# Token routing, local steps: scores as four products in 64x64 tiles of the array

## The chip, the cores and the metric

One core of one Trainium2 chip runs the whole program. The metric is the device time of one execution in microseconds (us). Engines are named as in the profile: PE is TensorE (matrix products; PEld is its weight load), DVE is VectorE, ACT is ScalarE, POOL is GpSimd, SP starts most DMAs. Everything is float32. A float32 product shows in the profile as two passes, each with its own weight load.

## What is computed

The program is a chain of eight layers on `x` (2 sequences of 512 tokens, 128 wide), each with a residual. The change lies in the fourth, `_L1_ffn_ref`, whose local part is a windowed attention over 16 heads of 64, windows of 64 tokens, each window looking at itself and at the one before:

```python
def local_mha(x, ln_g, ln_b, w_qkv, w_lo):
    ...
    q = q * cos + rotate_half(q) * sin
    k = k * cos + rotate_half(k) * sin
    nw = n // W                                   # W = 64
    ...
    bq = win(q)
    bk = look_around(win(k))                      # previous window and own: 128 keys
    bv = look_around(win(v))
    allow = (kpos[:, None, :] >= 0) & (kpos[:, None, :] <= qpos[:, :, None]) & (qpos[:, :, None] - kpos[:, None, :] <= W)
    sim = jnp.einsum('bhnqd,bhnkd->bhnqk', bq, bk) * DIM_HEAD ** (-0.5)
    sim = jnp.where(allow[None, None], sim, NEG)
    attn = jax.nn.softmax(sim, axis=-1)
    out = jnp.einsum('bhnqk,bhnkd->bhnqd', attn, bv)
    ...
    return out @ w_lo.T
```

Beside it a router (`coor_descent`, 20 iterations, then a top-k of 128) picks queries and keys for a second, routed attention; its results are scattered back and added to the local output.

## The kernel before

Layer 4 runs as a list of *steps*. A local step is one window of one sequence for one pair of heads; a *unit* is one pair of heads, 16 steps (2 sequences of 8 windows); there are 8 local units (`LOCAL_UNITS`), 128 local steps, and after them the routed units.

Each step passes through a pipeline of items: `score` (PE: queries against keys into PSUM), `best` (DVE, L1672: adds the band mask, keeps the maximum), then on ACT the exponential with its sum (L2143), `sum` (DVE's reciprocal L1690, POOL's normalisation L2375), `turn` (PE transposes, L1029), `turned` (ACT copies them out, L2155 or L2158), `value` (PE: tokens against probabilities), `mix` (ACT copies the product to `mixed`, L2175), and at the end of a unit `out` (PE: 8 passes of 512 columns with the folded value and output weights). In between run the pieces of the next unit: `proj` (PE, two products of 256 columns for a quarter of the unit's queries or keys), `read` (DVE, L1656: multiplies by cosine and sine out of PSUM into one of two buffers `ropes`), `add` (POOL: adds the two halves and writes queries, L2360, or keys, L2364).

The order of the items is written out by `l1f_schedule()`: one list, which every engine walks in order and from which it takes its own items. The list goes by *blocks* of two steps. In the block of step i stand, in this order: `mix` of i-10, `turned` of i-8, `sum` of i-4, `best` of i-2, `score` of i, `turn` of i-6, the works of step i, `value` of i-8, `out` where a unit has ended, the works of step i+1. Works are the pieces above and, on DVE and ACT, the iterations of the descent (`cd`, `cd_exp`: DVE L1612 to L1619, ACT L2196 and L2198) and the rounds of the top-k (L1633, L1646). They run from step 4 to about step 105 of the 128. At the beginning of the last local unit PE transposes the chosen places (`chosen`), DVE makes one-hot matrices of them (`chosen_v`, its last four instructions are L1763), PE turns these (`turn_q`), DVE copies them (`turn_qv`, L1773), and PE gathers the routed queries (`gather_q`).

A local score is one product of the full array: the queries of two heads stand block-diagonally in `qbd`, 128 columns per window, with zeros beside them, so that one product with 128 partitions of keys (two heads of 64) gives both heads' scores one above the other. Therefore POOL clears `qbd` once (L2342, two memsets, then a wait on `zero`), and writes a query piece with two instructions of 64 partitions, each followed by a wait for its end (`link`), while a key piece is one instruction of 128 partitions. Scores lie in two banks of PSUM, 4 and 5, the two steps of a pair in one bank, and pairs alternate between the banks; `score(i)` waits for the `best` of i-4 and i-3.

## Time and profile before

| | us |
|---|---|
| median of 3 runs | 794.65 |
| lowest and highest | 792.76, 798.98 |
| the profiled execution | 799.49 |
| its span on the core | 797.7 |
| PE busy | 692.6 |
| DVE busy | 415.8 |
| ACT busy | 379.6 |
| POOL busy | 328.9 |

The profile is of one execution; its rows are in microseconds from the start of the span. An instruction's duration covers its whole way through the engine, so consecutive instructions overlap, and what a stream of them costs is read from the distance of their starts. The local part of layer 4 begins with the first score at 272.5 us; the output products of its units begin at 307.7, 329.9, 351.9, 372.4, 392.5, 413.1 and 437.2 us.

### The profile page before, as it was taken

How to read it: one execution, taken by the hardware profiler on the slowest of the kernel's cores; microseconds unless marked ns; L12 is line 12 of the kernel's file. 1: busy time of each engine (PE TensorE's matmuls, PEld its weight loads, DVE VectorE, ACT ScalarE, POOL GpSimd, SP SyncE). 2: the span in 40 equal slices, each digit the busy share in tenths (PEclk: the TensorE clock that was granted, in tenths of full speed). 3: DMA queues.
4: the chain of work that ended last, by engine and by line, in shares of the span. 5: the costliest groups of instructions: out<-in, count | busy, mean ns of one | idle time of the engine just before them, and what ended most of it. 6: DMA issues, size and time to landing. Idle time of an engine off the chain costs nothing.

```text
span 797.7 us, 13286 instructions
## 1 busy us (share of the span) xinstructions
PE 692.6 (87%) x4349; PEld 509.9 (64%) x4349; DVE 415.8 (52%) x1218; ACT 379.6 (48%) x1150; POOL 328.9 (41%) x519
## 2 busy tenths in 40 slices
PE   6998899988897789999998899999999878766882
PEld 3654344445464668778887689899899634366772
DVE  3662979866525577778886233534434243361112
ACT  3464444445543456765555344444445434523551
POOL 0000234310001388888887146767566200005761
PEclk9698999997999899999999889999999979967996
DMA  9900112100000000000000000000000000026883
GB/s 383 402 24 1 54 50 56 53 1 1 2 1 1 1 2 1 1 2 1 1 1 2 1 1 2 1 2 1 1 1 2 0 1 0 2 77 213 253 244 119
DMA packets 11171, 39.15 MB, mean 49 GB/s; under 512 B 2032, under 2 KB 4088, under 8 KB 10464
## 3 DMA queue, kind: packets, MB, share of 16 engines
q1 hardware_dynamic: 9632, 35.29, 12.4%
q0 software_dynamic: 1472, 3.02, 1.4%
q8 instruction: 35, 0.57, 0.3%
q14 instruction: 32, 0.26, 0.1%
HBM read 34.93 MB, written 3.38 MB: 48 GB/s over the span
## 4 chain that ended last, share of the span: by engine, by line
PE 68%; DVE 11%; POOL 7%; ACT 6%; issue 5%; DMA 3%; SPq 0%; DVEq 0%; POOLq 0%; ACTq 0%
PE ps L714 60%; PE ps L1029 3%; PE ps L817 3%; POOL arena L2360 2%; POOL arena L2375 2%; DMA arena<-token_rows,index 1%; ACT ln L2026 1%; ACT ln L2027 1%; DVE arena L1458 1%; DVE small L1457 1%; POOL ln L2375 1%; POOL arena L2364 1%; ACT arena L2057 1%; ACT arena L2143 1%; DMA z<-in_x 1%
## 5 line engine op out<-in xcount | busy, mean ns | idle before, releaser
L714 PE MATMUL ps<-arena 128*128 128x128 f32 (+7 forms) x980 | 130.9, 346 | 26.2 <-DVE arena L1977 8.2
L714 PEld LDWEIGHTS ps<-arena 128*128 128x128 f32 (+5 forms) x980 | 101.8, 184 | 51.0 <-DVE arena L1458 12.4
L2375 POOL TENSOR_SCALAR arena<-arena,small 128x128 f32<-128x128 f32 (+1 forms) x160 | 92.3, 588 | 65.2 <-DVE small L1690 62.8
L714 PE MATMUL ps<-arena,w_1f 128*128 128x128 f32 (+3 forms) x416 | 91.3, 354 | 1.3 <-ACT arena L2177 1.0
L2336 POOL TENSOR_TENSOR arena<-arena 128x512 f32<-128x512 f32 x18 | 28.8, 1600 | 136.1 <-DVE arena L1539 136.1
L714 PEld LDWEIGHTS ps<-arena,w_1f 128*128 128x128 f32 (+1 forms) x416 | 64.4, 191 | 17.3 <-issue 12.1
L714 PE MATMUL ps<-y,shared_w 128*128 128x512 f32 x148 | 68.9, 609 | 1.9 <-DVE arena L1511 1.3
L714 PE MATMUL ps<-y,w_1f 128*128 128x256 f32 x256 | 67.8, 392 | 2.0 <-DVE ln L1656 2.0
L2409 POOL DMA_INDIRECT arena<-token_rows,index x23 | 22.4, 974 | 98.0 <-issue 98.0
L1656 DVE TENSOR_TENSOR ln<-ps,const 128x512 f32<-128x512 f32 x64 | 44.0, 687 | 31.2 <-PE ps L714 16.0
L2375 POOL TENSOR_SCALAR ln<-ln,small 128x128 f32<-128x128 f32 (+1 forms) x80 | 46.5, 592 | 25.9 <-DVE small L1690 24.5
L2360 POOL TENSOR_TENSOR arena<-ln 64x256 f32<-64x256 f32 x64 | 47.1, 736 | 15.8 <-DVE ln L1656 13.0
L714 PEld LDWEIGHTS ps<-y,shared_w 128*128 128x128 f32 x148 | 28.5, 196 | 38.1 <-issue 34.8
L714 PEld LDWEIGHTS ps<-y,w_1f 128*128 128x128 f32 x256 | 45.9, 197 | 9.9 <-DVE ln L1656 3.2
L2143 ACT ACTIVATE arena<-w_1x,small 128x128 f32<-128x128 f32 (+1 forms) x86 | 33.2, 389 | 34.0 <-DVE small L1672 33.9
L2296 ACT ACTIVATE arena<-ps,arena 128x128 f32<-128x128 f32 x92 | 26.2, 368 | 43.9 <-PE ps L714 43.9
L2177 ACT ACTIVATE arena<-ps 128x256 f32<-128x256 f32 x48 | 18.4, 384 | 51.5 <-PE ps L714 51.4
L2175 ACT ACTIVATE arena<-ps 128x256 f32<-128x256 f32 x64 | 24.0, 374 | 34.9 <-PE ps L714 34.8
L2342 POOL MEMSET arena<- 128x2048 f32 x2 | 3.5, 1804 | 88.4 <-DVE y L1405 88.4
L1457 DVE TENSOR_REDUCE small<-ps 128x8 f32<-128x616 f32 x32 | 25.4, 793 | 25.1 <-PE ps L714 25.1
L714 PE MATMUL ps<-shared_w,arena 128*128 128x128 f32 (+1 forms) x224 | 35.9, 284 | 1.2 <-ACT arena L2143 0.8
L1029 PE MATMUL ps<-const,arena 128*128 128x128 f32 (+1 forms) x160 | 33.2, 290 | 3.9 <-ACT arena L2158 1.3
(325 smaller groups left out, 1503.7 us busy)
## 6 DMA issues: line engine op xcount, KB each, us to landing
arena<-in_L SPq DMA_DIRECT2D x23, 514.0 KB, 5.0
w_1f<-in_L1f SPq DMA_DIRECT2D x1, 7168.0 KB, 30.4
arena<-expert_weights SPq DMA_DIRECT2D x8, 512.0 KB, 4.0
shared_w<-in_L SPq DMA_DIRECT2D x1, 2884.0 KB, 13.8
const<-in_const SPq DMA_DIRECT2D x1, 1437.0 KB
token_rows<-z SPq DMA_DIRECT2D x5, 256.0 KB, 2.6
null_sel<-in_null_sel SPq DMA_DIRECT2D x1, 1024.0 KB, 32.8
w_h<-in_hash SPq DMA_DIRECT2D x1, 1024.0 KB, 36.0
```

The source lines that it names most:

```text
L714: return nc.tensor.matmul(o, l, r, start=start, stop=stop, skip_group_check=True)
L817: last = nc.tensor.transpose(ps[0:GROWS[c], 4 + c, g * 128:(g + 1) * 128], sc_sb[t % 3][:, k0:k0 + GROWS[c]], ident)
L1029: nc.tensor.transpose(ps[0:m, 6, i % 2 * 128:(i % 2 + 1) * 128], p_t[i % PROBS][:, c0:c0 + m], ident)\
L1457: link(V.tensor_reduce(m[:, g, :], src[:, g], AX.X, ALU.max))
L1656: V.tensor_tensor(ropes[r % 2], slot(PROJ_NO[u, piece]), C("rope")[:, piece % 2 * S:(piece % 2 + 1) * S], ALU.mult)\
L2143: A(o, src, ACT.Exp, bias=negmax[:, i % 8:i % 8 + 1], scale=scale, accum_out=psums[:, i % 8:i % 8 + 1]).then_inc(f1["exp"], 1)
L2175: last = A(dst, src.rearrange("p (w h q) -> p w h q", w=2, q=W), ACT.Identity)
L2296: A(hidden[j % UP_RING][:, f * 128:(f + 1) * 128], ps[:, j % UP_RING, f * 128:(f + 1) * 128], ACT.Gelu_apprx_tanh, bias=staged[j % WEIGHTS ...
L2336: P.tensor_tensor(act_sb[k % 3], lg[j], sg[j], ALU.mult).then_inc(m0["wg"], 1)
L2360: link(P.tensor_tensor(dst, x[0], x[1], ALU.add))
L2375: P.tensor_scalar(p[:, c0:c0 + m], p[:, c0:c0 + m], r, None, ALU.mult).then_inc(f1["nrm"], 1)
L2409: P.indirect_dma_start(fetched[j % ROWS_AHEAD], None, token_rows[:, :], bass.IndirectOffsetOnAxis(ap=index[:, j:j + 1], axis=0))\
```

## The change

A local score becomes two products, one for each head: 64 partitions of queries against 64 partitions of keys, 64 output partitions. Head h has rows `h * 64` of the array, and its output columns are `(h + w) % 2 * 64`, so that the four products of two steps that follow each other lie in the four different quadrants of the array. Every step gets a bank of its own (4 or 5); `score(i)` waits for the `best` of i-2 and i-1. For that, `best` of a local step moves in the list from the block of i+2 to the block of i, right behind `score`; ACT's item, which had the same place, gets the name `soft` and stays where it was. The queries are stored without zeros (`qq` in place of `qbd`), so POOL's clearing goes and a query piece is one instruction like a key piece. Since odd steps have the heads exchanged, `mixed` gets another order, four quarters in place of two halves, which ACT writes and `out` reads.

```diff
--- before.py
+++ after.py
@@ -277,8 +277,10 @@
         out += pair("mix", i - MIX_LAG)
         out += pair("turned", i - TURNED_LAG)
         out += pair("sum", i - SUM_LAG)
-        out += pair("best", i - BEST_LAG)
+        out += pair("soft", i - BEST_LAG)
+        out += [x for x in pair("best", i - BEST_LAG) if STEPS[x[1]][0] >= LOCAL_UNITS]
         out += pair("score", i)
+        out += [x for x in pair("best", i) if STEPS[x[1]][0] < LOCAL_UNITS]
         out += pair("turn", i - TURN_LAG)
         out += works(i)
         out += pair("value", i - VALUE_LAG)
@@ -422,9 +424,9 @@
 
         a = Arena(arena, ARENA)
 
-        lb = [a.take(B * NW * 128 + B * S) for _ in range(2)]
-        qbd = [t[:, 0:B * NW * 128] for t in lb]
-        kk = [t[:, B * NW * 128:B * NW * 128 + B * S] for t in lb]
+        lb = [a.take(max(2 * T, 3 * ROUTED_Q)), a.take(2 * T)]
+        qq = [t[:, 0:T] for t in lb]
+        kk = [t[:, T:2 * T] for t in lb]
         s_t = [w_1x[:, k * 128:(k + 1) * 128] for k in range(4)]
         p_t = [a.take(130) for _ in range(4)]
         p_t += [ln[:, 3 * T - 130 * (k + 1):3 * T - 130 * k] for k in range(PROBS - 4)]
...
@@ -557,6 +559,8 @@
 
         def scores(i):
 
+            if STEPS[i][0] < LOCAL_UNITS:
+                return ps[:, 4 + i % 2, 0:256]
             return ps[:, 4 + i // 2 % 2, i % 2 * 256:(i % 2 + 1) * 256]
 
         def expert_of(k):
@@ -593,6 +597,11 @@
         def mixes(i):
 
             return ps[:, 7, i % 2 * 128:(i % 2 + 1) * 128]
+
+        def local_mixed(u, b, h):
+
+            quarters = mixed[u % 2].rearrange("p (n w q) -> p w n q", n=4, q=W)[:, b * 4:(b + 1) * 4]
+            return quarters[:, :, 0:4:3, :] if h == 0 else quarters[:, :, 1:3, :]
 
         def pairs_of(u):
 
@@ -989,7 +998,6 @@
 
                         pe.wait_ge(f1["cds"], 1)
                         pe.wait_ge(f1["zt"], 4)
-                        pe.wait_ge(f1["zero"], 1)
                     if u < LOCAL_UNITS and w == 0:
 
                         pe.wait_ge(f1["rope"], ROPE_PIECES * u + 4 * (b + 1))
@@ -998,14 +1006,19 @@
                             pe.wait_ge(*read_out(PROJ_NO[u, piece]))
                     if u >= LOCAL_UNITS and w >= 2 and routed(u)[2] == 0:
                         pe.wait_ge(*read_out(PROJ_NO[GATHER_PIECE_OF[b, w, routed(u)[0]], "gather"]))
-                    if i >= 4 and i % 2 == 0:
-
-                        pe.wait_ge(f1["max"] if STEPS[i - 3][0] < LOCAL_UNITS else f1["exp"], i - 2)
+                    if i >= 2 and i % 2 == 0:
+                        if u < LOCAL_UNITS or i - 4 < UNIT_END[LOCAL_UNITS - 1]:
+                            pe.wait_ge(f1["max"], i if u < LOCAL_UNITS else UNIT_END[LOCAL_UNITS - 1])
+                        else:
+                            pe.wait_ge(f1["exp"], i - 2)
                     o = scores(i)
                     if u < LOCAL_UNITS:
-                        k0 = b * S + max(w - 1, 0) * W
-                        last = mm(o[:, 0:nk], qbd[u % 2][:, (b * NW + w) * 128:(b * NW + w + 1) * 128],
-                                  kk[u % 2][:, k0:k0 + nk])
+
+
+                        t0, k0 = b * S + w * W, b * S + max(w - 1, 0) * W
+                        for h in range(2):
+                            r, c = h * W, (h + w) % 2 * W
+                            last = mm(o[c:c + W, 0:nk], qq[u % 2][r:r + W, t0:t0 + W], kk[u % 2][r:r + W, k0:k0 + nk])
                     else:
                         g, r = routed(u)[0], routed(u)[3]
                         queries = rq[r % 3][:, w * 4 * NQ:(w + 1) * 4 * NQ]
@@ -1050,8 +1063,7 @@
                             pe.wait_ge(f1["zt"], 2)
                         for h in range(2):
                             for b in range(B):
-                                last = mm(ps[:, b, :], head_weight("vo", 2 * u + h),
-                                          mixed[u % 2][:, h * T + b * S:h * T + (b + 1) * S],
+                                last = mm(ps[:, b, :], head_weight("vo", 2 * u + h), local_mixed(u, b, h),
                                           start=(u == h == 0), stop=False)
                         last.then_inc(f1["lo"], 1)
                         return
@@ -2169,10 +2181,9 @@
                         act.wait_ge(f1["lo"], last_u - 1)
                     src = ps[:, 7, 0:256]
                     if u < LOCAL_UNITS:
-                        t0 = b * S + w * W
-                        dst = mixed[u % 2].rearrange("p (h t) -> p h t", h=2)[:, :, t0:t0 + 2 * W].rearrange(
-                            "p h (w q) -> p w h q", q=W)
-                        last = A(dst, src.rearrange("p (w h q) -> p w h q", w=2, q=W), ACT.Identity)
+                        t0 = (b * 4 + w // 2) * W
+                        dst = mixed[u % 2].rearrange("p (n t) -> p n t", n=4)[:, :, t0:t0 + W]
+                        last = A(dst, src.rearrange("p (n q) -> p n q", q=W), ACT.Identity)
                     elif last_u == u:
                         last = A(mixed[u % 2][:, w * 128:(w + 2) * 128], src, ACT.Identity)
                     else:
@@ -2240,7 +2251,7 @@
                         projected(item[1], item[2])
                     elif item[0] == "out" and item[1] >= LOCAL_UNITS:
                         result(item[1])
-                    elif item[0] == "best":
+                    elif item[0] == "soft":
                         soft(item[1])
                     elif item[0] == "turned" and STEPS[item[1]][0] < LOCAL_UNITS:
                         turned(item[1])
@@ -2338,11 +2349,6 @@
             def l1f():
 
                 pool.wait_ge(s_y, 2 * LN_LOCAL + 2)
-                for u in range(2):
-                    last = P.memset(qbd[u], 0.0)
-                last.then_inc(f1["zero"], 1)
-                pool.wait_ge(f1["zero"], 1)
-
                 def rope(u, piece):
 
                     t = ropes[piece % 2]
@@ -2351,18 +2357,9 @@
 
                         pool.wait_ge(f1["score"], UNIT_END[u - 2])
                     b, half_no = piece // 4, piece % 2
-                    if piece // 2 % 2 == 0:
-                        c0 = b * NW * 128 + half_no * 2 * QS
-                        for h in range(2):
-                            r = slice(h * W, (h + 1) * W)
-                            dst = qbd[u % 2][r, c0:c0 + 2 * QS].rearrange("p (w h q) -> p w h q", h=2, q=W)[:, :, h, :]
-                            x = [t[r, k * QS:(k + 1) * QS].rearrange("p (w q) -> p w q", q=W) for k in range(2)]
-                            link(P.tensor_tensor(dst, x[0], x[1], ALU.add))
-                        P.engine_nop().then_inc(f1["rope"], 1)
-                    else:
-                        c0 = b * S + half_no * QS
-                        P.tensor_tensor(kk[u % 2][:, c0:c0 + QS], t[:, 0:QS], t[:, QS:S], ALU.add)\
-                            .then_inc(f1["rope"], 1)
+                    c0 = b * S + half_no * QS
+                    o = (qq if piece // 2 % 2 == 0 else kk)[u % 2]
+                    P.tensor_tensor(o[:, c0:c0 + QS], t[:, 0:QS], t[:, QS:S], ALU.add).then_inc(f1["rope"], 1)
 
                 def normalise(i):
```

## Rows read from the trace of the kernel before

**Rows 1.** The page: PE's busy time, share and instructions; POOL's busy tenths in slices.
```profile
PE 692.6 (87%) x4349; PEld 509.9 (64%) x4349; DVE 415.8 (52%) x1218; ACT 379.6 (48%) x1150; POOL 328.9 (41%) x519
...
POOL 0000234310001388888887146767566200005761
```

**Rows 2.** Stretches: length; busy (instructions) of PE, PEld, DVE, ACT, POOL; PE clock; DMA.
```profile
272.50:288.00 15.50, 14.56 (x74) 12.46 (x74) 9.72 (x40) 6.28 (x28) 11.02 (x17) 0.89 0.00 0
288.00:307.60 19.60, 16.94 (x98) 14.89 (x99) 14.57 (x63) 14.83 (x65) 17.35 (x27) 0.91 0.01 2
307.60:329.80 22.20, 20.54 (x122) 16.77 (x122) 16.59 (x72) 14.89 (x66) 18.29 (x29) 1.00 0.01 1
329.80:351.90 22.10, 20.64 (x122) 16.86 (x122) 17.03 (x71) 15.64 (x69) 18.25 (x29) 1.00 0.00 1
...
372.30:392.50 20.20, 20.20 (x123) 16.80 (x123) 16.55 (x66) 11.61 (x51) 17.54 (x29) 1.00 0.01 2
...
413.00:423.70 10.70, 10.70 (x60) 8.39 (x60) 7.53 (x29) 5.80 (x28) 9.30 (x14) 1.00 0.00 1
```

**Rows 3.** The chain's shares by line: first from 272.5 to 329.8, then 351.9 to 413.
```profile
by line: POOL arena L2375 20.7%; POOL arena L2360 20.4%; issue 15.0%; PE ps L714 13.6%; POOL arena L2364 10.5%; POOL ln L2375 10.3%; PE ps L1029 1.7%; DVE small L1615 1.6%; DVE ln L1656 1.4%; ACT arena L2143 1.0%; ACT arena L2196 1.0%; DVE 
...
by line: PE ps L714 65.2%; PE ps L1029 6.9%; POOL arena L2375 6.8%; POOL arena L2360 4.7%; issue 4.3%; DVE arena L1646 2.2%; DVE cd_top L1633 2.0%; POOL ln L2375 1.9%; ACT arena L2143 1.9%; DVE w_1x L1672 1.5%; ACT arena L2155 0.9%; ACT are
```

**Rows 4.** Timeline of PE, 383 to 386: start, duration, partitions*columns of the weights, out, passes.
```profile
383.03 0.38 PE L1029 MATMUL ps<-const,arena 128*128 128x128 f32 x2
383.34 0.90 PE L714 MATMUL ps<-arena,null_sel 64*128 64x128 f32 x4
384.08 1.03 PE L714 MATMUL ps<-y,w_1f 128*128 128x256 f32 x4
384.94 0.61 PE L714 MATMUL ps<-arena 128*128 128x128 f32 x4
385.39 0.38 PE L1029 MATMUL ps<-const,ln 128*128 128x128 f32 x2
...
386.05 1.03 PE L714 MATMUL ps<-y,w_1f 128*128 128x256 f32 x4
```

**Rows 5.** Timeline of PE where it works in tiles: of 64 rows, of 32 columns.
```profile
254.44 1.16 PE L714 MATMUL ps<-w_1f 64*128 64x128 f32 x16 [1.83 <-DVE w_1f L1385]
...
193.76 1.64 PE L714 MATMUL ps<-arena 128*32 128x256 f32 x24
195.33 1.64 PE L714 MATMUL ps<-arena,const 128*32 128x256 f32 x24
```

**Rows 6.** Timeline of POOL and PE at the start; in brackets idle time before, and who ended it.
```profile
267.53 3.19 POOL L2360 TENSOR_TENSOR arena<-ln 64x256 f32<-64x256 f32 x4 [10.23 <-DVE ln L1656]
270.87 1.52 POOL L2364 TENSOR_TENSOR arena<-ln 128x256 f32<-128x256 f32 x2
...
272.53 0.68 PE L714 MATMUL ps<-arena 128*128 128x64 f32 x4 [3.09 <-POOL arena L2364]
```

**Rows 7.** Timeline of DVE, 337 to 340.
```profile
337.07 0.15 DVE L1690 RECIPROCAL small<-small 128x2 f32<-128x2 f32 x1
...
337.55 0.08 DVE L1672 DVE_READ_ACCUMULATOR2_ANT small<- 128x1 f32 x1
338.31 0.69 DVE L1656 TENSOR_TENSOR ln<-ps,const 128x512 f32<-128x512 f32 x1 [0.69 <-PE ps L714]
...
339.76 0.23 DVE L1615 SCALAR_TENSOR_TENSOR small<-small 60x1 f32<-60x1 f32 x1 [0.70 <-ACT small L2198]
```

**Rows 8.** Timeline of DVE, 424 to 435, and PE's first gather.
```profile
424.90 0.69 DVE L1656 TENSOR_TENSOR ln<-ps,const 128x512 f32<-128x512 f32 x1 [1.66 <-POOLq L2361]
...
427.90 1.76 DVE L1763 TENSOR_TENSOR shared_w<-const,arena 128x224 f32<-128x224 f32 x4
...
431.84 3.01 DVE L1773 COPY shared_w<-ps 32x256 f32<-32x256 f32 x7 [0.34 <-PE ps L1133]
...
434.91 1.66 PE L714 MATMUL ps<-shared_w 64*128 64x64 f32 x25 [0.51 <-DVE shared_w L1773]
```

More of the change, by code:

```diff
@@ L543, in build @@
         f1 = {k: sem(f"f1_{k}") for k in ("rs", "xq", "xk", "cds", "proj", "projc", "rope", "score", "max", "exp", "rec",
-                                          "nrm", "turn", "ptc", "pv", "mixc", "cdm", "cdl", "zero", "acc", "lo",
+                                          "nrm", "turn", "ptc", "pv", "mixc", "cdm", "cdl", "acc", "lo",
                                           "projca", "null", "zr", "ztp", "zt", "choose", "chose", "gqc", "oh", "clear",
```

## Prediction

> **What bounds the kernel now.** I read the page first, then the stretches, then the chain of each stretch, then single rows. The page says that TensorE (PE) is busy for 87% of the span, but the slices show that POOL is nearly as full between about 260 and 420 us [rows 1]. That is the local part of token routing, and nothing outside it is touched, so the rest of the reading stays there.
>
> The stretches [rows 2] are cut where a local unit's output product (`out`, 8 passes of 512 columns) begins, so from 307.6 on each is one unit of 16 steps; one row stands for three alike (20.40, 20.20 and 20.50 us). Those three are full of PE: 20.20 busy of 20.20, at the full clock of 2.4 GHz. The unit before them takes 22.10, with PE idle for 1.46. The three stretches from 272.5 to 329.8 are another regime: PE is idle for 15.50 - 14.56 + 19.60 - 16.94 + 22.20 - 20.54 = 5.3 us, and the granted clock is 0.89 and 0.91 in the first two, so part of that time runs at 1.2 GHz; the loss against full speed is 0.11 x 15.50 + 0.09 x 19.60 = 3.5 us. The chain says who holds PE up there: POOL's lines have 62% of it (L2360, the two halves of a query piece, 20.4%), PE 15%. In the three full units PE has 72% [rows 3].
>
> So the change meets two regimes: 57 us in which POOL sets the pace, and 61 us in which PE does.
>
> **The change part by part.** *Score, on PE.* A float32 product runs as two passes. Before, a pair of steps is four passes of 128 columns: from 384.94 to 385.39, 0.45 us, 0.11 a pass [rows 4]. Afterwards a pair is four products of 64x64 in four different quadrants, eight passes. The trace has tiles of half the array's rows and tiles of a quarter of its columns, not quadrants: 16 passes of 64 rows take 1.16 us with 0.27 of tail, which is two at a time; 24 passes of 32 columns take 1.57 us from the first to the start of the next group, which is 0.065 a pass where one pass of a 256-column projection takes 0.22 (0.87 for four, 384.08 to 384.94), so nearly four at a time [rows 4, 5]. Both dimensions overlap, so I take all four quadrants together: two slots, 2 x 0.11 = 0.22 us.
>
> What that leaves out is going into a tile and out again. The same stretch shows it: a pair whose value products have 64 rows takes 384.08 - 383.03 = 1.05 us from its turns to the next projection, a pair with 128 rows 386.05 - 385.39 = 0.66 [rows 4]. The work is the same four passes and two turns, so one visit to a 64-row tile costs 0.39. Every local score pair now lies between a full-array projection and a full-array turn and pays such a visit: 0.22 + 0.39 = 0.61 against 0.45, **+0.16**, with the four starts apart by a few ns **+0.17 us a pair**. Bounds: if only half of the visit shows (shorter weight loads of 64 columns, the way out hidden), 0.22 + 0.20 - 0.45 = -0.03; if quadrants go only two at a time, 0.45 + 0.39 - 0.45 = +0.39. I take +0.17, since the 0.39 is measured on the nearest form and between the same neighbours.
>
> The Trainium skill, "TensorEngine Tiling (Array Packing)", Key Properties, says that changing the tiling mode drains the array, and its Theoretical Speedup gives up to 2x for each small dimension. By the second alone a pair would cost its two slots, 0.22 us, and the change would gain 0.23 a pair; by the first it pays a drain each way. The trace agrees with the first: the 0.39 above.
>
> *Rope addition, on POOL.* A query piece was two instructions on 64 partitions with a wait for each: four of them, two pieces, take 3.19 us, and key pieces of one instruction 1.52 for two [rows 6]. Both kinds now cost 0.76, so a query piece saves about 0.8 us, and a unit has four: 3.2 us of POOL a unit. POOL is busy for 17.54 of 20.20 in a full unit [rows 2], so it falls to about 14.3. Where PE is full this is worth nothing.
>
> *Start.* The first score waited 3.09 us for POOL's first four pieces [rows 6]; two of them are query pieces in series, so it starts **1.6 us** earlier. The cleared query buffers (two memsets and a wait) are off that path: POOL ended them and then still waited 10 us for the first piece; nothing.
>
> *From 272.5 to 329.8.* With POOL relieved, at most the 5.3 of idle and the 3.5 of slow clock come back, 8.8 us. Up to the `out` at 329.8 there are 21 score pairs, x 0.17 = 3.6 us more PE. PE cannot get all of it: the next unit still has 1.5 us of idle, and its neighbours on VectorE (DVE) and ScalarE (ACT) stay. I take 7.6 back: 3.6 - 7.6 = **-4.0** (bounds: 8.8 back and a free score, -8.8; half back, -0.8).
>
> *Unit from 329.8.* 8 x 0.17 = +1.4, and of the 1.5 idle some 0.9 is given back: **+0.5** (-1 to +2).
>
> *Three full units.* 24 x 0.17 = **+4.1** (-0.7 to +5).
>
> *The order on DVE.* `best(i)` moves ahead by a block, to just behind `score(i)`, and `score(i+2)` waits for it, since a bank holds one step. Queued behind `best(i)` on DVE are the descent or top-k step and the rope read of that block; behind them the reciprocal of the next. Before, DVE already ran `best` right behind its score and waited for PE's projection afterwards (reciprocal and best 337.07 to 337.63, then 0.69 idle for PE) [rows 7]. So the pair's maxima still fit: score 0.61 and tail 0.17, best 0.5, is 1.3 us, and the next score comes after 386.05 - 384.08 + 0.17 = 2.14 [rows 4]; 0.8 us are left, more behind an `out`. Cost nothing on average, covered by that 0.8; if the cover is gone see the first rival.
>
> *The way to the routed part.* From 413 to 423.7 four more pairs pay 0.17: +0.7. Then DVE's works of a block stand behind that block's score. `chosen_v` (its last four instructions end at 429.66) could start as soon as PE's `chosen` turns were done; now it also waits for a score pair and its maxima behind them, about 1.3 us. The copies of `turn_qv` (3.01 us from 431.84), for which PE's gather at 434.91 waits, get the same wait. The two are 1.3 each but PE's own scores fill the first, so one shows. Before it, the last rope read waited 1.66 us for POOL and PE for that read [rows 8]; that is the -0.1 to -0.4 which a faster POOL gives. Together **+2.0** (0 to +3). Three later score pairs: **+0.3**.
>
> The layout of `mixed` costs nothing: same instructions, same columns on ACT and in `out`, runs of 64 as before.
>
> **Sum:** -1.6 - 4.0 + 0.5 + 4.1 + 2.0 + 0.3 = +1.3 us. The profiled execution took 799.49 us, so it would take 800.8; it lies 4.8 above the median of the three runs shown (794.65), which gives **796 us**.
>
> **The rivals.** *DVE becomes the bound (slower).* DVE is busy 17.03 of 22.10 in the unit with descent steps, 2.1 us a block of two steps [rows 2], and a descent step can itself wait 0.70 for ACT [rows 7]. Once that makes `best(i)` end more than 0.8 us late, PE's next score waits, and turns wait for reciprocals that are a block later. At 0.3 us in each of some 42 blocks that have descent or top-k work: +12.6, **808 us**. For it: before, PE could be a whole block ahead of `best`. Against it: DVE still has a fifth of every unit free, and each `out` gives 3.4 us to catch up. Chance 0.12.
>
> *Quadrants go two at a time (slower).* +0.39 a pair in place of +0.17, in the 57 pairs up to 423.7: +12.5, **808 us**. Against it are the two overlaps in [rows 5]. Chance 0.07.
>
> *The visit is nearly free (faster).* At -0.03 a pair the relief of POOL stays: -1.6 - 8.0 - 1.0 - 0.7 + 1.3, about -10, **786 us**. If nothing of it showed, 0.22 - 0.45 = -0.23 a pair, the full units and the one before would give back 5.5 + 2 more and the start of the local part as much as POOL allows: some -18, 777 us. Against both is the visit in [rows 4]. Chance 0.12, of which 0.03 for the second. (The second is what the Theoretical Speedup of the page named above would do.)
>
> **How the numbers follow.** My forecast has 0.69; its own range is 789 to 803. With one of the two slower rivals partly in and the faster one at its edge, the range is **786 to 807**. A measurement of this kernel can tell about 1% (8 us) from no change; faster by over 1% holds the third rival, 0.11; slower by over 1% the first two, 0.19; within 1% the rest, **0.70**.
>
> **What would show it.** In the changed profile: pairs of score passes in 64*64 form, eight within 0.25 to 0.3 us, and the next turn 0.2 behind them (score pair 0.6 in all); full units of 21.4 to 21.8 us; POOL's share of the chain between 271 and 328 gone and that stretch about 53 us; POOL busy near 14 a unit. I am wrong if a score pair takes over 0.75 us or under 0.5, if PE shows waits for L1672 in front of the score, or waits for L2375 in front of the turns in most blocks.

## The result, and the profile after

The changed kernel takes 803.13 us (median of 7 runs, 799.46 to 805.47) where the kernel before takes 797.03 (7 runs beside it, 792.16 to 798.98): ratio 1.0075, 95% interval 1.0044 to 1.0106. That is slower, by 0.4 to 1.1%, and so "within 1%" for the point value and at its edge for the interval. The profiled execution took 805.47 us (span 803.7), against 799.49 (797.7) before.

Line numbers move: `mm` is L723 (before L714), the turns L1042 (L1029), the rope read L1668 (L1656), `best` L1684 (L1672), the reciprocal L1702 (L1690), the last instruction of a descent step L1631 (L1619). On ACT the softmax exponential is L2155 (L2143), the copies for the turns L2167 and L2170 (L2155, L2158), the descent's exponential L2207 (L2196); on POOL the rope addition is L2362 and the normalisation L2372.

The page first, with PE's totals and POOL's tenths in slices; they answer to [rows 1].

```profile
PE 695.3 (87%) x4605; PEld 481.2 (60%) x4605; DVE 414.5 (52%) x1218; ACT 378.0 (47%) x1150; POOL 300.8 (37%) x485
...
POOL 0000234400000365666676255757667200005771
```

POOL lost 28 us, as meant, and PE as a whole is only 2.7 us busier (695.3 against 692.6), of a loss of 6.0 in the span. So more than half of the loss is time in which PE stands idle. Next the stretches, cut again where an output product begins (from the second line's end on); columns as in [rows 2].

```profile
271.00:290.00 19.00, 15.60 (x108) 10.35 (x108) 12.48 (x54) 9.45 (x41) 10.21 (x17) 1.00 0.01 2
290.00:310.50 20.50, 16.39 (x110) 10.94 (x109) 14.11 (x58) 11.76 (x52) 14.50 (x22) 0.83 0.00 1
310.50:336.20 25.70, 22.35 (x154) 14.26 (x153) 16.18 (x69) 15.73 (x68) 14.08 (x24) 0.93 0.01 1
336.20:359.80 23.60, 20.75 (x154) 13.74 (x154) 15.30 (x73) 15.53 (x68) 13.97 (x23) 1.00 0.00 1
...
401.70:422.30 20.60, 20.60 (x154) 13.67 (x153) 16.69 (x65) 11.35 (x50) 14.48 (x25) 1.00 0.00 1
422.30:446.90 24.60, 21.13 (x178) 14.62 (x177) 16.70 (x73) 11.49 (x51) 15.28 (x25) 0.93 0.01 1
446.90:474.40 27.50, 26.68 (x230) 20.65 (x230) 10.00 (x42) 15.07 (x59) 10.78 (x22) 0.94 0.01 1
```

Up to 336 us the local part became much slower: PE is idle for 3.4, 4.1 and 3.4 us of these stretches, and in two of them part of the time runs at the lower clock. Of the three full units the first has 0.6 us of idle time, the others are full, 20.6. The last stretch, 437 to 472 us before, is 7.6 us shorter. Set side by side, from the starts of the first score and of the output products in the two profiled executions (the first score: 272.53 and 270.51; "ahead of the local part" ends with PE's first projection, 265.56 and 264.96):

```
stretch                              before   after   difference   predicted
ahead of the local part                                  -0.6          0
to the first score                                       -1.4         -1.6
first score to second output product  57.33   65.76     +8.4         -4.0
next unit                             22.04   23.56     +1.5         +0.5
three full units                      61.19   62.49     +1.3         +4.1
sixth to seventh output product       24.07   24.64     +0.6         +2.0
seventh to eighth                     35.05   27.48     -7.6         +0.3
the rest of the program              325.47  329.21     +3.7          0
sum                                                      +6.0         +1.3
```

Three numbers were not foreseen: +8.4, -7.6 and, in layers that nobody touched, +3.7. The chain from 271 to 336 us answers to the first line of [rows 3]:

```profile
by line: PE ps L723 59.1%; PE ps L1042 7.7%; issue 6.1%; DVE arena L1631 5.2%; DVE ln L1668 4.8%; ACT arena L2207 4.2%; DVE w_1x L1684 2.7%; DVE small L1627 2.1%; DVE small L1630 2.1%; ACT arena L2167 1.6%; DVE small L1624 1.4%; ACT arena L
```

POOL is no longer among its larger shares, as predicted, and in its place stand DVE's descent (L1624 to L1631) and ACT's exponential of it (L2207). The waits of the same stretch (in all, times, longest) name the pair:

```profile
ACT arena L2207 <- DVE arena L1631: 13.2, 6, 4.2
...
PEld ps L1042 <- POOL arena L2372: 6.5, 6, 2.2
...
PE ps L1042 <- ACT arena L2167: 5.3, 3, 2.0
```

Before, from 272.5 to 329.8, the first of these was a small one:

```profile
ACT arena L2196 <- DVE arena L1619: 2.3, 2, 1.7
```

One case in the timeline of the changed kernel, from DVE to PE:

```profile
300.84 1.02 POOL L2372 TENSOR_SCALAR ln<-ln,small 128x64 f32<-128x64 f32 x2 [1.46 <-DVE small L1702]
...
302.00 0.29 DVE L1684 CUSTOM_DVE_ANT_0 w_1x<-ps,const 128x128 f32<-128x128 f32 x1 [1.26 <-PE ps L723]
...
302.98 1.34 DVE L1631 TENSOR_SCALAR arena<-arena,small 60x448 f32<-60x448 f32 x1
...
304.36 0.58 ACT L2207 ACTIVATE arena<-arena 60x448 f32<-60x448 f32 x1 [2.24 <-DVE arena L1631]
...
305.43 0.36 ACT L2167 ACTIVATE arena<-ps 128x256 f32<-128x256 f32 x1
...
305.94 0.38 PE L1042 MATMUL ps<-const,ln 128*64 128x128 f32 x2 [1.97 <-ACT arena L2167]
```

DVE waits 1.26 us for PE's scores, because `best` now stands first in its queue. Only then comes the descent step, ended by L1631. ACT has been waiting for that for 2.24 us with its exponential; behind it in ACT's queue stands the copy L2167, and PE's next turn waits 1.97 us for that copy. PE holds itself up: its score lets DVE go on, DVE lets ACT go on, and ACT lets PE turn. POOL, which the waits above name beside ACT, is not what this turn waits for: it takes the probabilities (`ln`) that POOL wrote from 300.84 to 301.86, four us earlier.

**Theory A**, formed from this: the loss is the place of the descent steps behind the block's maxima, in a ring of queues that each run in order. **Theory B**: it is the banks, one step to a bank, so that score and maxima take turns. **Theory C**: the visits to 64-row tiles cost more there than in the full units.

### The profile page after: what moved, and what is told of

Read it like the earlier page. It is cut to its first block, busy times and chain, and to the rows that moved or that the text cites. A ratio compares the mean times of both kernels' runs of the same rounds, so it can differ in the third digit from the quotient of the medians.

```text
span 803.7 us, 13731 instructions
## 1 busy us (share of the span) xinstructions
PE 695.3 (87%) x4605; PEld 481.2 (60%) x4605; DVE 414.5 (52%) x1218; ACT 378.0 (47%) x1150; POOL 300.8 (37%) x485
## 4 chain that ended last, share of the span: by engine, by line
PE 72%; DVE 12%; ACT 6%; DMA 4%; issue 3%; POOL 2%; SPq 0%; DVEq 0%; ACTq 0%; POOLq 0%
PE ps L723 63%; PE ps L1042 4%; DMA arena<-token_rows,index 3%; PE ps L826 3%; ACT ln L2038 1%; ACT ln L2039 1%; DVE arena L1470 1%; DVE small L1469 1%; POOL arena L2406 1%; POOL place_rows L2412 1%; ACT arena L2069 1%; DVE arena L1631 1%; ACT arena L2207 1%; ACT arena L2078 0%; DMA z<-in_x 0%
## 5 line engine op out<-in xcount | busy, mean ns | idle before, releaser
L723 PE MATMUL ps<-arena 64*64 64x128 f32 (+6 forms) x1236 | 118.2, 335 | 21.6 <-DVE arena L1470 7.4
L2372 POOL TENSOR_SCALAR arena<-arena,small 128x128 f32<-128x128 f32 (+1 forms) x160 | 92.0, 586 | 78.8 <-DVE small L1702 74.4
L723 PEld LDWEIGHTS ps<-arena 64*64 64x64 f32 (+4 forms) x1236 | 75.1, 159 | 62.0 <-issue 28.4
L723 PE MATMUL ps<-arena,w_1f 128*128 128x128 f32 (+3 forms) x416 | 94.7, 363 | 1.3 <-ACT arena L2188 1.0
L2362 POOL TENSOR_TENSOR arena<-ln 128x256 f32<-128x256 f32 x64 | 46.8, 732 | 108.6 <-DVE ln L1668 108.5
L723 PEld LDWEIGHTS ps<-arena,w_1f 128*128 128x128 f32 (+1 forms) x416 | 65.6, 193 | 19.6 <-issue 14.3
L723 PE MATMUL ps<-y,w_1f 128*128 128x256 f32 x256 | 67.6, 389 | 3.8 <-DVE ln L1668 3.8
L723 PE MATMUL ps<-y,shared_w 128*128 128x512 f32 x148 | 68.8, 608 | 1.9 <-DVE arena L1523 1.3
L2372 POOL TENSOR_SCALAR ln<-ln,small 128x128 f32<-128x128 f32 (+1 forms) x80 | 46.3, 590 | 39.6 <-DVE small L1702 39.5
L1684 DVE CUSTOM_DVE_ANT_0 w_1x<-ps,const 128x128 f32<-128x128 f32 (+1 forms) x128 | 30.7, 277 | 54.4 <-PE ps L723 54.2
L723 PEld LDWEIGHTS ps<-y,w_1f 128*128 128x128 f32 x256 | 44.9, 193 | 12.7 <-DVE ln L1668 5.7
L723 PEld LDWEIGHTS ps<-y,shared_w 128*128 128x128 f32 x148 | 28.4, 195 | 38.1 <-issue 34.8
L1668 DVE TENSOR_TENSOR ln<-ps,const 128x512 f32<-128x512 f32 x64 | 43.7, 685 | 2.1 <-PE ps L723 0.8
L1042 PE MATMUL ps<-const,arena 128*128 128x128 f32 (+1 forms) x160 | 34.2, 296 | 6.4 <-ACT arena L2167 5.2
L2155 ACT ACTIVATE arena<-w_1x,small 128x128 f32<-128x128 f32 (+1 forms) x86 | 33.1, 392 | 6.6 <-DVE small L1684 6.6
L723 PE MATMUL ps<-shared_w,arena 128*128 128x128 f32 (+1 forms) x224 | 34.9, 278 | 1.2 <-ACT arena L2155 0.8
```

Source lines behind the costliest of these rows:

```text
L723: return nc.tensor.matmul(o, l, r, start=start, stop=stop, skip_group_check=True)
L1042: nc.tensor.transpose(ps[0:m, 6, i % 2 * 128:(i % 2 + 1) * 128], p_t[i % PROBS][:, c0:c0 + m], ident)\
L1668: V.tensor_tensor(ropes[r % 2], slot(PROJ_NO[u, piece]), C("rope")[:, piece % 2 * S:(piece % 2 + 1) * S], ALU.mult)\
L1684: V.tensor_tensor_reduce(s_t[i % 4][:, 0:nk], scores(i)[:, 0:nk], C("band")[:, 128 - nk:128], -DH1 ** -0.5, 3e38, ALU.add, ALU.min, m).the ...
L2155: A(o, src, ACT.Exp, bias=negmax[:, i % 8:i % 8 + 1], scale=scale, accum_out=psums[:, i % 8:i % 8 + 1]).then_inc(f1["exp"], 1)
L2362: P.tensor_tensor(o[:, c0:c0 + QS], t[:, 0:QS], t[:, QS:S], ALU.add).then_inc(f1["rope"], 1)
```

## The experiments

All ratios are against the kernel before, timed on the same chip, with their 95% intervals. This table gives the same stretches as above, from the profile of each kernel.

```
                         score to    next   three full  sixth to  seventh    ratio
                         2nd output  unit   units       seventh   to eighth
before                     57.33     22.04    61.19      24.07     35.05
changed                    65.76     23.56    62.49      24.64     27.48    1.0075
changed, again             64.08     25.15    62.48      27.11     28.03    1.0073
descent first              53.01     20.63    61.88      23.95     27.47    0.9928
descent first, again       53.00     20.63    61.89      23.95     27.48    0.9894
exponential later          56.94     21.16    62.22      25.13     27.90    0.9899
order only                 62.32     23.20    64.31      25.32     27.33    1.0141
order in last unit only    57.44     22.07    61.23      25.71     26.61    0.9933
POOL's relief only         53.74     21.23    60.17      22.57     31.79    0.9831
no exchange of heads       66.33     24.42    66.54      26.92     27.59    1.0101
choice first too           53.01     20.63    61.89      28.67     26.90    0.9875
choice first too, again    53.01     20.63    61.88      28.66     26.89    0.9884
```

### Descent steps ahead of the maxima

```diff
+    def early(i):
+        own = {k for at, kind, k in cd if kind == "cd_exp" and i <= math.ceil(at) <= i + 1}
+        items = []
+        for x in works(i) + works(i + 1):
+            if x[0] == "cd" and x[1] in own:
+                break
+            if x[0] in ("cd", "cd_take"):
+                items.append(x)
+        return items
...
+        ahead = early(i)
+        out += ahead
         out += pair("score", i)
         out += [x for x in pair("best", i) if STEPS[x[1]][0] < LOCAL_UNITS]
         out += pair("turn", i - TURN_LAG)
-        out += works(i)
+        out += [x for x in works(i) if x not in ahead]
```

> The changed kernel, but DVE takes a descent or top-k step ahead of the block's maxima, wherever the exponential it needs lies in an earlier block. Theory A (a descent step now stands behind maxima that wait for the score of the same block; ACT's next descent exponential waits for it, with the copies behind which PE's turns wait): the output products of units 0 to 2, at 310.5, 336.3 and 359.8 us in the changed kernel, come 2, 5 to 6 and 7 to 9 us earlier, the rest stays, about 794 to 796 us as a run, 0.99 to 1.0 of the kernel before, and ACT's waits for DVE's descent in 271 to 336 fall from 13.2 us to below 4. Theory B (a bank per step: score and maxima take turns): nothing moves by more than 1.5 us, ratio 1.005 to 1.01. Theory C (the visits to tiles cost more in that stretch): as B.

791.1 us against 797.04, ratio 0.9928 (0.9902 to 0.9954). The first column of the table fell from 65.8 to 53.0 and the next unit from 23.6 to 20.6, more than the numbers given for A. ACT's waits for the descent in the first 53 us (268 to 321), and then these 53 us in two stretches:

```profile
ACT arena L2219 <- DVE arena L1643: 3.5, 4, 1.6
```

```profile
268.50:300.50 32.00, 29.14 (x224) 20.12 (x225) 24.07 (x107) 20.98 (x92) 24.13 (x36) 1.00 0.00 1
300.50:321.50 21.00, 20.65 (x154) 13.69 (x153) 16.08 (x73) 15.87 (x68) 16.51 (x27) 1.00 0.01 2
```

3.5 us in place of 13.2, and the second stretch is nearly full of PE. Of the 12.8 us that this order brings, 7.7 are idle time of PE (3.2 us here, 10.9 in the changed kernel's first three stretches). The other 5.1 are PE's busy time for the same work, 49.8 us in place of 54.9, counted from the first score; the granted clock is 1.00 here, 0.83 and 0.93 in two of the three stretches there. Banks, tiles and the place of the maxima are those of the changed kernel, so B and C fall as the cause of the loss.

### The order alone

```diff
-        out += pair("best", i - BEST_LAG)
+        out += pair("soft", i - BEST_LAG)
+        out += [x for x in pair("best", i - BEST_LAG) if not 0 <= x[1] < UNIT_END[LOCAL_UNITS - 1]]
         out += pair("score", i)
+        out += [x for x in pair("best", i) if 0 <= x[1] < UNIT_END[LOCAL_UNITS - 1]]
...
```

> The kernel before, with nothing but the local maxima moved ahead to their own block: full-array scores, two steps in a bank, two banks, POOL's block-diagonal queries. Theory A: the second and third output products come 3 to 9 us later than in the kernel before (PE then waits for ACT's copies, ACT for DVE's descent), and the stretch from 447 to 472 us gets 7 to 10 us shorter; ratio 0.995 to 1.01. Theory B and C: no loss before 372 us (under 1.5), so that the gain behind 447 us is left: ratio 0.985 to 0.992.

807.58 us against 797.04, ratio 1.0141 (1.0089 to 1.0192): without one 64x64 tile, and with two steps to a bank, the loss is there, +5.0 to the second output product, and so is the gain behind the seventh, -7.7. It is slower than the 1.01 that A allowed. ACT's waits from 272 to 334:

```profile
ACT arena L2198 <- DVE arena L1621: 14.6, 8, 3.8
```

The same wait, at about the size that it has in the changed kernel (13.2). What A did not say is the +3.1 us in the three full units, where PE waits for POOL in front of its turns (1.5 us in five short waits): POOL is busy for 17.3 to 17.6 us of each of these units, so it can hardly catch up on a late start; that this is the reason was not tried. In the changed kernel, with POOL at 14.5, that part is +0.6 against the kernel with the descent first.

### The order in the last local unit alone

```diff
-        out += pair("best", i - BEST_LAG)
+        out += pair("soft", i - BEST_LAG)
+        out += [x for x in pair("best", i - BEST_LAG) if not UNIT_FIRST[LOCAL_UNITS - 1] <= x[1] < UNIT_END[LOCAL_UNITS - 1]]
         out += pair("score", i)
+        out += [x for x in pair("best", i) if UNIT_FIRST[LOCAL_UNITS - 1] <= x[1] < UNIT_END[LOCAL_UNITS - 1]]
...
```

> The kernel before, with the local maxima moved ahead in the last local unit alone (steps 112 to 127), which has no descent step. Theory A, with the gain behind 447 us put down to the maxima coming ahead of DVE's one-hot matrices: nothing moves up to 430 us, then the stretch from 437 to 472 us gets 7 to 10 us shorter; ratio 0.987 to 0.992. If that gain needs the tiles, the banks or POOL's relief: ratio 0.998 to 1.002.

791.55 us against 797.04, ratio 0.9933 (0.9911 to 0.9956), a little above the interval expected: -8.4 us behind the seventh output product, as expected for A, and +1.6 ahead of it, which was not expected to move. So the gain needs neither tiles nor POOL's relief. What it is made of is in the timeline of the kernel before, from 444 us on:

```profile
444.01 1.03 DVE L1796 TENSOR_TENSOR w_1f<-const,arena 128x384 f32<-128x384 f32 x2 [7.12 <-PE ps L714]
...
445.03 0.27 DVE L1672 CUSTOM_DVE_ANT_0 w_1x<-ps,const 128x128 f32<-128x128 f32 x1
...
445.34 0.40 ACT L2143 ACTIVATE arena<-w_1x,small 128x128 f32<-128x128 f32 x1 [2.02 <-DVE small L1672]
...
446.12 0.45 ACT L2218 ACTIVATE shared_w<-ps,bias 128x256 f32<-128x256 f32 x1
446.63 0.68 PEld L714 LDWEIGHTS ps<-shared_w,w_1f 128*128 128x128 f32 x4 [2.23 <-ACT shared_w L2218]
```

DVE's one-hot matrices for the gather (L1796) wait 7.12 us for PE, `best` of two steps whose scores began at 440.60 stands behind them, ACT's softmax behind `best`, the gather's copy (L2218) behind the softmax, and PE waits for the copy. It happens twice (2.0 and 1.7 us), and from the first of these waits on the granted clock falls; it stays low while PE is full again: the kernel before, then the kernel with the order of the last unit alone.

```profile
444.40:453.60 9.20, 5.51 (x29) 4.74 (x26) 2.92 (x14) 3.13 (x12) 2.19 (x4) 0.81 0.00 0
453.60:463.60 10.00, 9.98 (x94) 8.82 (x95) 1.68 (x10) 3.68 (x15) 2.36 (x4) 0.55 0.00 0
```

```profile
444.00:454.00 10.00, 9.54 (x123) 8.47 (x122) 3.91 (x17) 5.50 (x23) 3.37 (x6) 1.00 0.00 0
```

At 0.55 of full speed, PE's 10 us before are 5.5 us of work. So the waits cost about 3.7 us and the clock behind them, by estimate, some 4 to 5 more, and with `best` ahead of the one-hots both are gone: it is a ring like that of the loss, with the roles exchanged.

### POOL's relief alone

```diff
-                        for h in range(2):
-                            r = slice(h * W, (h + 1) * W)
...
-                            link(P.tensor_tensor(dst, x[0], x[1], ALU.add))
-                        P.engine_nop().then_inc(f1["rope"], 1)
+                        dst = qbd[u % 2][:, c0:c0 + 2 * QS].rearrange("p (w h q) -> p w h q", h=2, q=W)[:, :, 0, :]
+                        x = [t[:, k * QS:(k + 1) * QS].rearrange("p (w q) -> p w q", q=W) for k in range(2)]
+                        P.tensor_tensor(dst, x[0], x[1], ALU.add).then_inc(f1["rope"], 1)
```

> The kernel before, with POOL's query piece as one instruction of 128 partitions (the second head's query columns stay zero and the first head's hold both heads, so the local scores are others; all other work is the same). The prediction's step: first score 1.6 us earlier, the stretches from 272.5 to 329.8 shorter by 4 to 8.8 us, full units unchanged, ratio 0.988 to 0.993. If POOL was not what held PE there: under 2 us after the start, ratio 0.996 to 1.0.

This kernel leaves out the second head's own query columns, so its local scores are not the program's; its instructions are otherwise those of the kernel before. 783.73 us against 797.04, ratio 0.9831 (0.9794 to 0.9868), more than expected. The start is the one predicted for the change:

```profile
269.01 0.68 PE L714 MATMUL ps<-arena 128*128 128x64 f32 x4 [1.68 <-POOL arena L2361]
```

1.68 us of waiting in place of the 3.09 of [rows 6]. Then -3.6 up to the second output product (4 to 8.8 expected), -0.8 in the next unit, -1.0 in the full units, -1.5 and -3.3 behind them; the last is mostly the clock, granted at 0.91 there against 0.80, behind waits that are nearly the same (3.3 us in place of 3.7). With the start that is -11.6 us. The prediction's terms for POOL add up to some -10 (1.6, 7.6, 0.9 and up to 0.4), so in sum POOL's relief is worth about what they say, but less in the stretch where the prediction put most of it and more in others. The rest of the 15.4 us by which this profiled execution is shorter lies ahead of the local part and behind it.

### The exponential a block later

```diff
+        out += [x for x in works(i - 2) + works(i - 1) if i and x[0] == "cd_exp"]
         out += pair("soft", i - BEST_LAG)
...
-        out += works(i)
+        out += [x for x in works(i) if x[0] != "cd_exp"]
...
-        out += works(i + 1)
+        out += [x for x in works(i + 1) if x[0] != "cd_exp"]
```

> The changed kernel, cut at the other end: the order on DVE stays (descent steps behind the block's maxima), but ACT takes a descent exponential one block later, behind the copies for the turns and ahead of the next softmax exponential. Theory A (the turns wait for copies that stand behind an exponential that waits for the descent): the waits of PE for ACT's copies in the stretch up to 360 us go, the output products of units 0 to 2 come 5 to 9 us earlier than in the changed kernel, ratio 0.993 to 1.0; what a later exponential costs the descent itself may leave waits on DVE of 1 to 3 us. Rival (the loss is DVE's own lateness: maxima that wait for the score hold up descent and rope reads, whatever ACT does): nothing gained, ratio 1.005 to 1.012.

790.91 us against 798.35, ratio 0.9899 (0.9863 to 0.9935), better than the 0.993 expected at best. DVE's order is untouched; only what stands behind ACT's waiting exponential is another. The stretch to the second output product is 56.9 in place of 65.8, the next unit 21.2 in place of 23.6. Waits from 271 to 328:

```profile
DVE small L1628 <- ACT small L2210: 4.1, 3, 1.9
...
ACT arena L2208 <- DVE arena L1632: 3.0, 5, 2.0
...
PE ps L1043 <- ACT arena L2171: 0.3, 1, 0.3
```

PE's waits for ACT's copies (L2171 here) are 0.3 us, where the changed kernel has 5.3 and 1.7 (L2167 and L2170). The price named beforehand shows as well: DVE waits 4.1 us for the later exponential, and up to the second output product this order brings 4 us less than the descent steps first. The rival named beforehand, DVE's own lateness, would have left the loss as it was. The descent steps first open the ring at DVE, the later exponential opens it at the opposite end, at ACT; the one takes 12.8 us away and the other 8.8, so the ring is shown.

### Without the exchange of the heads

```diff
-                            r, c = h * W, (h + w) % 2 * W
+                            r, c = h * W, h * W
```

with the two-halves layout of `mixed` of the kernel before.

> The changed kernel without the exchange of the heads in odd steps: both steps of a pair use the same two quadrants, so the four products go two at a time; the mixed layout is that of the kernel before. Quadrants as the trace shows them in the changed kernel (four starts within 20 ns): 0.16 to 0.25 us more a pair, full units of 21.9 to 22.7 in place of 20.6, some 8 to 12 us in all less what hides in the descent's waits, ratio 1.012 to 1.022. If the exchange is worth nothing (the drain around the visit is the whole price): full units 20.6 to 20.8, ratio as the changed kernel, 1.005 to 1.010.

806.9 us against 798.35, ratio 1.0101 (1.0066 to 1.0135), below the 1.012 expected: up to the second output product it is only 0.6 and 2.3 us longer than the changed kernel's two profiles, so part of it seems to hide in the waits of the descent. Full units of 22.06 us in place of 20.63 are as expected for quadrants that run together in the changed kernel. Timelines of PE, first this kernel, then the changed one:

```profile
400.24 0.65 PE L723 MATMUL ps<-arena 64*64 64x128 f32 x8
400.83 0.41 PE L1042 MATMUL ps<-const,arena 128*64 128x128 f32 x2
```

```profile
405.13 1.03 PE L723 MATMUL ps<-y,w_1f 128*128 128x256 f32 x4
406.09 0.45 PE L723 MATMUL ps<-arena 64*64 64x128 f32 x8
406.47 0.44 PE L1042 MATMUL ps<-const,arena 128*128 128x128 f32 x2
...
407.19 0.60 PE L723 MATMUL ps<-y,w_1f 128*128 128x256 f32 x2
```

From the score to the turns 0.59 us two at a time, 0.38 four at a time; over a unit the exchange is worth 1.43 / 8 = 0.18 us a pair.

### The copies of the choice first too

```diff
-            if x[0] in ("cd", "cd_take"):
+            if x[0] in ("cd", "cd_take", "chosen_v", "turn_qv"):
```

> As the kernel with descent steps first, and in the last local unit DVE also takes the last one-hots of the choice and the copies of the turned ones ahead of the block's maxima. The prediction's step for the way to the routed part (each of the two waits for a score pair, some 1.3 us): the stretch from 404 to 428 us is 1.0 to 1.8 us shorter, the rest unchanged, ratio 0.988 to 0.993. If the wait is hidden: no change against the kernel with descent steps first, 0.991 to 0.995.

788.57 us against 798.35, ratio 0.9875 (0.9847 to 0.9903), but the stretch that should have become 1.0 to 1.8 us shorter took 28.67 us in place of 23.95. Timed again beside the kernel with the descent first alone, on one chip:

> The kernel with descent and top-k steps first, again, timed in more rounds as the version that may beat both kernels: ratio 0.989 to 0.995 if its first result holds (0.9928); from 0.997 up it was that chip.

> The kernel that also takes the last one-hots and the copies of the turned ones first, beside the one above on the same chip. If the wait of PE's gather for those copies (1.4 us) is really saved: 1 to 2 us below the kernel above, ratio lower by 0.001 to 0.003. If it is only handed to the scores behind them (waits of 0.6 and 1.7 us for the maxima stood there in the first profile): no difference above 1 us.

788.68 us and 787.04 us, against 797.39: ratios 0.9894 (0.9858 to 0.9930) and 0.9884 (0.9846 to 0.9921). PE's waits from 404 to 437 us, of the first and of the second, and then the second's stretch:

```profile
PE ps L735 <- DVE shared_w L1797: 1.4, 1, 1.4
```

```profile
PE ps L735 <- DVE small L1696: 2.3, 2, 1.7
```

```profile
404.40:433.10 28.70, 25.11 (x179) 17.95 (x178) 16.15 (x73) 12.06 (x52) 15.44 (x25) 0.74 0.00 1
```

The wait for the copies is gone, and two waits for the maxima have come in its place: handed on, as the second expectation says. The clock is at 0.74 there and 1.00 in the kernel with the descent first, and the stretch is 4.7 us longer; the untouched layers from 640 us on are 5.0 us shorter in turn (below). The medians differ by 1.6 us, which is inside the spread of the runs (785.7 to 789.7 and 787.5 to 789.5), so whether anything is gained stays open. The kernel with the descent steps first beats the kernel before by 0.5 to 1.4% over the intervals of two series, and with it the changed kernel, whose ratios are 1.0075 and 1.0073.

### The changed kernel again

> The changed kernel again, as the level for this group: ratio 1.004 to 1.011, output products of units 0 to 2 at 310 to 311, 336 to 337, 359 to 360 us, and the later layers as the clock is granted there: 2 to 8 us over the kernel before from 650 us on if that belongs to the kernel, none if it belongs to the execution.

804.82 us against 798.35, ratio 1.0073 (1.0045 to 1.0102). The first two output products came at 308.98 and 334.59, 1.5 us earlier than expected, the third at 359.74. From the eighth on, this execution took as long as the kernel before, so the +3.7 of the first table is not a fixed part of the change. What differs is the granted clock. The same product, behind the same idle time, first in the kernel before, then in the changed kernel's first profile:

```profile
660.37 3.70 PE L714 MATMUL ps<-y,w 128*128 128x512 f32 x8 [2.88 <-DVE y L1399]
```

```profile
662.85 4.63 PE L723 MATMUL ps<-y,w 128*128 128x512 f32 x5 [2.88 <-DVE y L1411]
```

Eight passes of 512 columns begin within 3.1 us in the one (0.43 apart, at 2.4 GHz); in the other the five that this view holds begin within 3.6 us (0.85 apart, at 1.2 GHz).

## Why the prediction was right, and where it was not

The time, 803.1 us, lies in the range of 786 to 807 and on the side that was held most likely, within 1%; the value of 796 is 7 us too low: 4.8 because the change costs 6.1 and not 1.3, and the rest because the kernel before came out 2.4 higher in the seven runs beside it. The time is also just past the forecast's own range, 789 to 803. That it fell in the wider one is in good part luck: two large errors of the sum, about +12 and -8, cancel for the most part, and so do three smaller ones (-2.8 in the full units, -1.4 in the stretch to the seventh output product, +3.7 behind the local part). Of the signs named beforehand, POOL's share of the chain went and up to 422 us no score waits for the maxima, as said; the full units of 21.4 to 21.8 us (20.6) and the 53 us from the first score to the second output product (65.8) did not come.

**The order on DVE: wrong, and the main error.** "Cost nothing on average, covered by that 0.8" is right for what it looked at: in 271 to 360 us no wait of PE for L1684 in front of a score shows up. But the step that says who waits for what is queued behind `best` stopped at DVE. It named the descent step there and did not ask who needs its result: ACT's exponential, and behind that in ACT's queue the copies for the turns. Order cost +12.8 us up to the second output product (65.76 against 53.01 with the descent first) and +2.9 in the next unit. Of the 12.8, some 5 are the lower clock. The first rival had the right engine and sign and the wrong path: 0.3 us in each of 42 blocks through PE's next score, which shows no wait, and turns that wait for late reciprocals, where the turn read above waits for ACT's copy. Its price, +12.6, is near by accident.

**The order at the end: missed, with the other sign.** The +2.0 for the way to the routed part (its own parts, 0.7 and 1.3 less 0.1 to 0.4, make 1.6 to 1.9) is right in place and mechanism: PE's gather waits 1.51 us for the copies of `turn_qv`, before 0.51 [rows 8].

```profile
444.72 1.66 PE L723 MATMUL ps<-shared_w 64*128 64x64 f32 x25 [1.51 <-DVE shared_w L1785]
```

The order in the last unit alone has +1.6 there, and in the changed kernel POOL's relief takes most of it back (+0.6). But the argument ended at 437 us with "three later score pairs: +0.3", and the rows read stop there as well ([rows 2] at 423.7, [rows 8] at 434.9). The next 35 us, with PE idle for 4 of them and the clock at 0.80, stand in no row, and 7.6 us lay there.

**The score pair: right in kind, its price sized at double.** All four quadrants run together, as argued from [rows 5]; the second rival is out (1.43 us a unit more when they don't). From the score to the turns it takes 0.38 us, before 0.45 [rows 4]; going in takes longer, 0.96 from the projection to the score (405.13 to 406.09) against 0.86, and so does the way from the turns to the next projection, 0.72 (406.47 to 407.19) against 0.66. In full units the pair costs (20.63 - 20.01) / 8 = +0.08 us more than a full-array pair with the same relief of POOL, not +0.17. By the prediction's own sum (0.22 + visit - 0.45) that makes the visit 0.31, not the 0.39 of [rows 4], which had weights of 128 columns; whether the columns are the reason was not tried. At 0.08, 24 pairs cost 1.9 us, not 4.1; with 0.6 of a wait for POOL in the first of these units, and 1.2 that POOL's relief takes off the 61.19 of the kernel before, that is the +1.3 measured. The Trainium skill, "TensorEngine Tiling (Array Packing)", Key Properties, says that a change of the tiling mode drains the array; the 0.10 us more on the way in and the 0.06 on the way out agree in sign. Its Theoretical Speedup (up to 2x for each small dimension) is seen in part for the products: eight passes take 0.38 us up to the turns, where eight of 0.11 one behind the other would by estimate take 0.88. It is not seen for the pair, which takes 0.08 us more than before. The third rival's 786, the lower end of the range, is counted from the forecast of 796; its -10 from the 794.65 of the kernel before would give 785.

**POOL: right in sign, spread otherwise.** POOL left the chain and is busy for 14.5 us of a full unit, as said. The start is -1.4 (predicted -1.6). Alone the relief is worth -11.6 us, about the sum of the prediction's terms for it, but only 3.6 lie between the first score and the second output product, where the prediction put 7.6; in the changed kernel the ring hides that part, and the kernel with the descent first shows it (53.0, with 21 pairs at +0.08 in it, so 6 back).

**The +3.7 behind 474 us** belongs to none of the terms. In the second profile of the same kernel it is absent, and other stretches of the local part are longer (27.1 in place of 24.6, 25.2 in place of 23.6).

## What to carry to other kernels

In a list that every engine walks in order, moving an instruction that waits for the newest result ahead of others delays each of these by that wait: follow every one of them to its reader on another engine, and from there to what stands behind the reader, until the path closes or ends in slack. Put work whose inputs are already there ahead of the one that waits; here that one change of the list turned 0.7% slower into 0.7 to 1.1% faster. And read the stretch behind the last edit as closely as those ahead of it: an order that is moved can also take away a wait that nobody had on the list.

## What the runs showed of the hardware

Four 64x64 products in different quadrants start within 20 ns of each other (406.09 to 406.11), and their second passes 0.16 us later.

A wait of a few us on PE can cost as much again through the clock, but need not. From 437 to 472 us in the kernel before some 3.7 us of waits were followed by 10 us at a granted clock of 0.55; with nearly the same waits POOL's relief alone has 0.91 over that stretch against 0.80, and the kernel with the order alone has PE idle for 4.0 of the 20 us from 290 to 310, at a granted clock of 1.00. Where it falls repeated in two kernels: two profiles of the descent-first kernel, on different chips, agree within 0.02 us in every stretch of the table, and so do the two with the choice first. In the latter a fall between 404 and 433 us (+4.7) goes with 5.0 us less in untouched layers between 640 and 700 us. The changed kernel's two profiles do not repeat: they differ from each other in the same way. What links the two places is not settled by these runs.
